# Two of layer 1's three weight matrices made ternary on POOL, and the two additions to x in either order

### Which function is being tuned?

```python
def ternary_quant(w):                 # layer 0: W_up, W_gate, W_down
    scale = mean(abs(w)) + 1e-8
    return clip(round(w / scale), -1, 1) * scale
def _quantize(w):                     # layer 1: w1, w2, w3
    return clip(round(w / (mean(abs(w)) + 1e-8)), -1, 1)

xn = layernorm(x)
x = x + scan(xn) + W_down @ (silu(W_up @ xn) * (W_gate @ xn))     # layer 0
xn = layernorm(x)
x = x + linear_attention(xn) + w3 @ (sigmoid(w1 @ xn) * (w2 @ xn))  # layer 1
```

### What does the change do?

POOL, not DVE, makes w2 and w3 ternary, by the same three operations each, in slots 3 to 20 of the first sequence; DVE keeps w1 in slot 0. POOL has intermediate buffers of its own. The waits on the finished weights follow. The addition of y (the scan's result) and that of the FFN to x may now be issued in either order, as the tables say. Most entries of the tables of all engines are new; they move by 0 to some 15 slots, mostly by 0 to 3.

```diff
+G_WEIGHTS = of((3, 8, 10, 11, 16, 20),
-V_WEIGHTS = of((0, 0, 0, 2, 3, 4, 10, 14, 16),
+V_WEIGHTS = of((0, 0, 0),
-G_ATTN = of((9, 18, 38, 47),
+G_ATTN = of((14, 15, 37, 54),
-V_DOWN = of((34, 38, 66, 69),
+V_DOWN = of((36, 38, 66, 69),
     (35, 38, 66, 69),
-    (36, 38, 64, 68))
+    (35, 40, 66, 68))
-V_ADD_Y = of((19, 36, 49, 65),
-    (18, 33, 51, 66),
-    (18, 33, 49, 65))
+V_ADD_Y = of((17, 38, 49, 65),
+    (19, 33, 50, 67),
+    (18, 33, 50, 68))
...
+        pool_lo, pool_hi = (hid1_raw[:, BT * H + n * (RAW1 // 2):BT * H + (n + 1) * (RAW1 // 2)].bitcast(f16) for n in range(2))
...
             def high1(m, s):
                 act.wait_ge(r1_done, S1 * m + s + 1)
+                if m == 0 and s == 0:
+
+                    act.wait_ge(quant_pool, 2)
...
+            def quantise1(b, i):
+
+                if b:
+                    return
+                n, size = 1 + i // 3, (KC * F1, RAW1)[i // 3]
+                src, q = raw1[:, n, 0:size], (W2_Q, W3_Q)[i // 3]
+                if i == 0:
+
+                    pool.wait_ge(th_read, 4)
+                    pool.wait_ge(quant, 3)
+                if i % 3 == 0:
+                    nc.gpsimd.tensor_scalar(pool_lo[:, 0:size], src, scale_sb[:, 2, 3 + n:4 + n], q, ALU.is_lt, ALU.mult)\
+                        .then_inc(quant_self, 1)
+                elif i % 3 == 1:
+                    nc.gpsimd.tensor_scalar(pool_hi[:, 0:size], src, scale_sb[:, 1, 3 + n:4 + n], q, ALU.is_gt, ALU.mult)\
+                        .then_inc(quant_self, 1)
+                else:
+                    pool.wait_ge(quant_self, 2 * n)
+                    w = (q_w2, q_w3)[i // 3]
+                    nc.gpsimd.tensor_tensor(out=w[:, :, :].rearrange("p k m -> p (k m)"), in0=pool_hi[:, 0:size],
+                                            in1=pool_lo[:, 0:size], op=ALU.subtract).then_inc(quant_pool, 1)
+                    pool.wait_ge(quant_pool, n)
...
+            def y_first(b, k):
+
+                return V_ADD_Y[b][k] <= V_DOWN[b][k]
+
             def add_y(b, k):
                 j, c = k // 2, k % 2
                 dve.wait_ge(red_done, GROUPS * b + 4 * k + 4)
-                if c == 0:
+                if y_first(b, k):
+                    dve.wait_ge(xc_in[(NJ * b + j) % 3], 16 * ((NJ * b + j) // 3 + 1))
+                else:
+                    dve.wait_ge(ffn_added, 4 * b + k + 1)
...
             def to_tokens(m, p):
                 bank = x_bank("tok", m, p)
-                pe.wait_ge(x2_done, 4 * m + (2 if p < 2 else 4))
+                pe.wait_ge(ffn_added, 4 * m + (2 if p < 2 else 4))
+                pe.wait_ge(y_free, 4 * m + (2 if p < 2 else 4))
```

More of the change, by code:

```diff
@@ L62, in of @@
     return first, middle, middle, last
[L65 to L79, removed]
-A_NORM0 = of((-32, -32, 1, 1),
[L81 to L86, removed]
+A_TANH0 = of((1, 4, 6, 6, 11, 14, 21, 27, 29, 30, 33, 35, 41, 50, 55, 59),
+    (0, 5, 8, 12, 13, 20, 24, 28, 31, 38, 43, 44, 47, 50, 56, 60),
+    (0, 5, 8, 12, 13, 20, 24, 28, 31, 36, 43, 45, 47, 51, 57, 58))
+A_GATE0 = of((4, 15, 31, 52),
+    (5, 19, 40, 54),
+    (5, 18, 39, 53))
+A_HIGH0 = of((3, 7, 11, 16, 26, 29, 31, 33, 42, 46, 61, 62),
+    (2, 9, 15, 19, 28, 30, 33, 45, 49, 53, 59, 61),
+    (1, 11, 13, 17, 26, 30, 33, 45, 48, 50, 60, 61))
+A_TANH1 = of((53, 57, 62, 66, 73, 74, 81, 87, 90, 94, 99, 104),
+    (55, 59, 61, 67, 73, 75, 81, 87, 91, 94, 98, 104),
+    (54, 61, 64, 64, 69, 74, 78, 85, 92, 93, 106, 114))
+A_HIGH1 = of((54, 63, 64, 67, 77, 78, 82, 90, 95, 95, 102, 106),
+    (59, 62, 67, 70, 77, 77, 87, 91, 93, 95, 105, 105),
+    (59, 62, 68, 69, 73, 76, 83, 90, 94, 113, 116, 118))
+A_NORM0 = of((-32, -32, 1, 1),
+    (-31, -27, 2, 2),
+    (-30, -29, 1, 1))
+A_PARTS0 = of((-27, -24, 2, 5),
+    (-26, -22, 5, 7),
+    (-26, -22, 5, 12))
+A_LOW = of((-20, 7),
     (-21, 12),
-    (-18, 14))
-A_SP = of((-16, -11, 14, 14),
+    (-21, 15))
+A_SP = of((-16, -11, 9, 17),
     (-17, -12, 15, 17),
[L91 to L94, removed]
+    (-16, -13, 17, 19))
+A_EXP = of((-11, 19),
+    (-11, 22),
+    (-11, 20))
 A_LN = of((-7, 24),
@@ L97 @@
     (-8, 25))
[L98 to L103, removed]
+A_TOK = of((39, 41, 69, 71),
+    (43, 45, 69, 71),
+    (44, 45, 64, 65))
+A_NORM1 = of((45, 45, 73, 74),
+    (47, 47, 73, 73),
+    (47, 47, 72, 72))
 A_PARTS1 = of((46, 48, 76, 77),
     (48, 49, 75, 76),
[L106 to L110, removed]
+    (48, 48, 73, 73))
+A_K = of((51, 54, 58, 60, 79, 81, 84, 86),
+    (51, 55, 58, 60, 78, 80, 85, 87),
+    (50, 56, 57, 59, 77, 80, 83, 88))
+A_KEEP = of((61,),
     (63,),
@@ L113 @@
 A_Q = of((64, 74, 91, 93),
[L114 to L132, removed]
+    (64, 73, 89, 92),
+    (62, 73, 83, 101))
+A_BACK = of((97, 98, 105, 108),
+    (94, 96, 98, 104),
+    (110, 112, 112, 115))
+G_GATE0 = of((7, 24, 35, 55),
+    (6, 26, 44, 58),
+    (10, 23, 43, 56))
+G_LOW0 = of((4, 11, 13, 17, 26, 28, 31, 39, 45, 51, 61, 61),
+    (2, 10, 18, 20, 30, 30, 39, 47, 50, 54, 60, 61),
+    (2, 12, 18, 23, 30, 31, 38, 46, 51, 55, 60, 64))
+G_LOW1 = of((60, 63, 65, 69, 78, 79, 85, 92, 95, 103, 104, 106),
+    (59, 62, 71, 73, 80, 84, 90, 92, 95, 104, 109, 109),
+    (60, 65, 74, 76, 76, 88, 88, 98, 110, 112, 114, 119))
@@ L133 @@
+G_RSTD0 = of((-44, 2),
+    (-34, 1),
+    (-30, -1))
+G_RSTD1 = of((44, 72),
     (47, 73),
-    (45, 73))
+    (47, 74))
 G_PART0 = of((-26, -21, 22, 26),
[L136 to L140, removed]
-G_ATTN = of((9, 18, 38, 47),
+    (-21, -9, 26, 26),
+    (-23, -15, 23, 26))
+G_PART1 = of((48, 49, 76, 78),
+    (52, 52, 77, 79),
+    (51, 54, 79, 82))
+G_WEIGHTS = of((3, 8, 10, 11, 16, 20),
+    (4, 6, 9, 13, 16, 20),
+    (4, 6, 9, 13, 16, 20))
@@ L157 @@
-V_GATE1 = of((54, 61, 63, 67, 74, 76, 82, 89, 92, 96, 101, 106),
-    (56, 60, 63, 69, 75, 76, 86, 90, 92, 96, 100, 106),
-    (55, 62, 66, 72, 72, 83, 86, 86, 100, 113, 123, 136))
-V_DOWN = of((34, 38, 66, 69),
+G_STEP = of((-6, -5, 24, 27),
+    (-7, -4, 26, 34),
+    (-7, 2, 26, 32))
+G_Q = of((73, 75, 92, 96),
+    (68, 80, 91, 92),
+    (65, 85, 88, 107))
+V_GATE0 = of((2, 6, 7, 9, 13, 18, 25, 28, 30, 33, 34, 38, 44, 53, 57, 61),
+    (1, 6, 10, 13, 16, 23, 26, 30, 33, 39, 45, 46, 49, 53, 57, 61),
+    (1, 6, 9, 13, 15, 22, 27, 29, 34, 37, 45, 46, 48, 53, 58, 60))
@@ L161 @@
+V_TIMES0 = of((3, 7, 9, 13, 26, 29, 31, 34, 38, 44, 58, 62),
+    (1, 10, 14, 17, 27, 30, 33, 45, 46, 50, 58, 61),
+    (2, 10, 13, 17, 27, 29, 35, 45, 47, 49, 59, 62))
+V_GATE1 = of((54, 60, 63, 67, 74, 76, 82, 89, 92, 96, 102, 106),
+    (56, 60, 63, 69, 75, 76, 87, 89, 92, 95, 104, 106),
+    (56, 66, 72, 76, 76, 76, 78, 88, 90, 114, 114, 134))
+V_DOWN = of((36, 38, 66, 69),
     (35, 38, 66, 69),
-    (36, 38, 64, 68))
-V_WEIGHTS = of((0, 0, 0, 2, 3, 4, 10, 14, 16),
-    (0, 0, 1, 3, 6, 6, 9, 14, 16),
-    (0, 0, 1, 3, 6, 6, 9, 14, 16))
+    (35, 40, 66, 68))
@@ L166 @@
+V_WEIGHTS = of((0, 0, 0),
+    (0, 0, 1),
+    (0, 0, 1))
 A_SUM0 = of((-48, -48, 0, 0),
-    (-47, -46, -4, -2),
-    (-46, -46, -12, -11))
+    (-47, -44, -3, -2),
+    (-46, -43, -13, -11))
 G_MEAN0 = of((-45, 0),
-    (-44, -3),
-    (-36, -8))
+    (-43, -1),
+    (-35, -6))
 A_SQUARE0 = of((-44, -44, 0, 0),
[L173 to L177, removed]
-A_SQUARE1 = of((43, 43, 72, 72),
-    (46, 46, 71, 72),
-    (46, 46, 67, 67))
-V_ADD_Y = of((19, 36, 49, 65),
-    (18, 33, 51, 66),
-    (18, 33, 49, 65))
@@ L184 @@
-V_OUT = of((101, 108, 112, 118),
[L185 to L195, removed]
+    (-41, -40, 1, 1),
+    (-34, -32, -4, -1))
+G_MEAN1 = of((41, 70),
+    (46, 71),
+    (46, 68))
+A_SQUARE1 = of((43, 43, 72, 72),
+    (46, 46, 72, 72),
+    (46, 46, 68, 68))
@@ L196 @@
+V_ADD_Y = of((17, 38, 49, 65),
+    (19, 33, 50, 67),
+    (18, 33, 50, 68))
+V_OUT = of((101, 108, 112, 118),
+    (104, 108, 112, 118),
+    (138, 141, 142, 149))
+A_STORE = of((106, 109, 115, 127),
+    (103, 107, 119, 122),
+    (118, 124, 132, 144))
+A_SEED = of((0, 21, 38, 49),
+    (4, 21, 37, 52),
+    (4, 20, 35, 52))
+P_CLEAR = of((20, 20, 37, 50),
+    (2, 20, 35, 51),
+    (2, 20, 35, 52))
 V_BLOCKS = of((88,),
     (90,),
-    (91,))
-V_DENS = of((89, 100),
+    (88,))
+V_DENS = of((91, 99),
@@ L200 @@
     (91, 96),
-    (100, 117))
-V_DIV = of((95, 96, 103, 104),
+    (107, 117))
+V_DIV = of((95, 96, 103, 105),
     (94, 96, 99, 102),
-    (112, 112, 124, 132))
+    (111, 115, 122, 132))
 P_REDUCE = 1
[L207 to L222, removed]
-    (48, 49, 73, 76),
-    (48, 50, 78, 78))
@@ L225 @@
[L225 to L239, removed]
+P_U0 = of((1, 3, 4, 5, 13, 15, 21, 23, 25, 28, 31, 33, 36, 47, 54, 57),
+    (-2, 4, 5, 12, 13, 17, 23, 28, 32, 36, 42, 44, 47, 50, 56, 60),
+    (0, 4, 8, 11, 13, 17, 24, 28, 31, 36, 42, 43, 47, 52, 57, 58))
@@ new lines @@
+P_G0 = of((2, 3, 5, 10, 14, 16, 19, 25, 25, 31, 33, 34, 41, 46, 53, 58),
+    (-1, 4, 8, 13, 15, 17, 25, 28, 33, 39, 44, 47, 49, 50, 57, 60),
+    (0, 4, 8, 13, 14, 18, 25, 29, 31, 39, 43, 46, 48, 50, 58, 60))
```

(89 more changed lines are left out.)

### What did one profiled run look like?

The page is one execution under the profiler, slowest core; times in us unless marked ns, Lnnn a source line. Parts: engine busy times, 40 slices in busy tenths (PEclk is TensorE's granted clock), DMA queues, the critical chain, the costliest instruction groups (busy, mean ns, idle before and its releaser), DMA issues.

```text
span 781.8 us, 11044 instructions
## 1 busy us (share of the span) xinstructions
PE 679.9 (87%) x3066; PEld 296.4 (38%) x3066; DVE 640.1 (82%) x836; ACT 581.4 (74%) x1289; POOL 586.5 (75%) x539
## 2 busy tenths in 40 slices
PE   4437559688979899999989999999899999898998
PEld 2111113224424444435424454334335543353573
DVE  3999798999888988889989998889899999972131
ACT  4775676698999965788999875898999747665630
POOL 2577698999879895797979896888988985943231
PEclk9997568889999999999999999999999999999999
DMA  9742246144424250536342524335141615000001
GB/s 323 194 135 59 80 106 137 30 137 104 111 47 111 58 140 19 127 90 150 79 93 74 132 57 92 102 92 151 28 112 55 162 30 132 15 13 1 1 1 54
DMA packets 40770, 71.04 MB, mean 91 GB/s; under 512 B 3907, under 2 KB 10374, under 8 KB 40710
## 3 DMA queue, kind: packets, MB, share of 16 engines
q1 hardware_dynamic: 38406, 66.15, 33.9%
q10 hardware_dynamic: 2304, 4.20, 1.4%
HBM read 32.06 MB, written 4.72 MB: 47 GB/s over the span
## 4 chain that ended last, share of the span: by engine, by line
PE 48%; ACT 19%; issue 12%; DVE 10%; POOL 9%; DMA 1%; ACTq 0%; DVEq 0%; SPq 0%; POOLq 0%
PE pa L1410 13%; POOL b_ring L995 5%; DVE xr L1187 4%; PE y L1492 4%; PE pz L1511 3%; PE px L1624 3%; PE px L1547 3%; PE pz L1507 2%; PE px L1620 2%; PE px L1544 2%; PE pz L1565 2%; ACT junk L686 2%; ACT xr L634 2%; DVE prod L1201 2%; PE px L1597 1%
## 5 line engine op out<-in xcount | busy, mean ns | idle before, releaser
L995 POOL TENSOR_TENSOR b_ring<-dtb,bc 128x512 f32<-128x512 f32 x256 | 323.9, 1280 | 39.3 <-DVE xr L1187 28.5
L634 ACT ACTIVATE xr<-dtb,small 128x512 f32<-128x512 f32 x256 | 176.4, 691 | 38.7 <-DVE prod L1201 29.9
L1187 DVE TENSOR_TENSOR_SCAN xr<-xr,carry,b_ring 128x512 f32<-128x512 f32 x128 | 163.9, 1281 | 13.1 <-ACT xr L634 12.9
L1187 DVE TENSOR_TENSOR_SCAN xr<-xr,b_ring 128x512 f32<-128x512 f32 x128 | 156.6, 1224 | 20.9 <-ACT xr L634 14.6
L1201 DVE TENSOR_TENSOR prod<-xr,bc 128x512 f32<-128x512 f32 x256 | 172.5, 674 | 0.8 <-PE y L1492 0.7
L1410 PE MATMUL pa<-wide,q_w 128*128 128x512 f16 (+1 forms) x384 | 98.1, 388 | 9.4 <-ACT th L668 3.1
L1014 POOL TENSOR_TENSOR hid_raw<-th,hid_raw 128x512 f16<-128x512 f32 (+1 forms) x48 | 55.4, 1157 | 42.2 <-ACT hid_raw L672 42.1
L1492 PE MATMUL y<-prod,small 128*32 128x512 f32 x512 | 74.6, 657 | 6.1 <-DVE prod L1201 6.1
L1410 PE MATMUL pa<-xh,q_up 128*128 128x512 f16 x128 | 51.9, 405 | 25.9 <-DVE th L1207 23.3
L1008 POOL TENSOR_TENSOR hid<-th,hid 128x512 f16<-128x512 f32 x48 | 55.6, 1159 | 23.6 <-ACT hid L659 23.6
L1221 DVE SCALAR_TENSOR_TENSOR th<-th,pa 128x512 f32<-128x512 f32 (+1 forms) x48 | 32.6, 679 | 39.8 <-ACT th L668 20.3
(11 more groups left out here) (199 smaller groups left out, 1254.2 us busy)
## 6 DMA issues: line engine op xcount, KB each, us to landing
bc<-bc_scratch SPq DMA_DIRECT2D x64, 256.0 KB, 3.1
dtb<-dt_sb SPq DMA_DIRECT2D x64, 256.0 KB, 4.3
dtb<-dtu SPq DMA_DIRECT2D x64, 256.0 KB, 4.8
xtok<-in_x_tok SPq DMA_DIRECT2D x8, 512.0 KB, 5.7
xc<-in_x_cm SPq DMA_DIRECT2D x8, 512.0 KB, 6.4
out_cm<-xc ACTq DMA_DIRECT2D x16, 256.0 KB, 2.1
wide<-in_w SPq DMA_DIRECT2D x2, 704.0 KB, 12.0
hid_raw<-in_w_up SPq DMA_DIRECT2D x1, 1024.0 KB, 7.8
```

The lines of the kernel that those rows point to most:

```text
L634: nc.scalar.activation(xr[:, n % RING, :], dtb[:, 0, slot, :], ACT.Exp, scale=a_neg[:, k:k + 1]).then_inc(a_done, 1)
L995: nc.gpsimd.tensor_tensor(out=b_ring[:, n % BRING, :], in0=dtb[:, 1, slot, :], in1=bc[:, 0, nb, :], op=ALU.mult).then_inc(b_done, 1)
L1187: nc.vector.tensor_tensor_scan(out=bank, data0=bank, data1=b_ring[:, n % BRING, :], initial=carry[:, v:v + 1] if j else 0.0, op0=ALU.mult, ...
```

### What were the times without the change?

| what | value |
|---|---|
| time, median of 3 runs | 784.6 us (782.61 to 785.44) |
| profiled execution | 783.38 us |
| its span on the core | 781.8 us |
| PE busy | 679.9 us (87%) |
| DVE busy | 640.1 us (82%) |
| POOL busy | 586.5 us (75%) |
| ACT busy | 581.4 us (74%) |
| mean granted TensorE clock | 0.962 |

### What was expected?

The prediction took the scan's pace on DVE, and the chains through DVE, to set the order in the first sequence. It summed 784.6 - 7.4 (DVE's relief) + 3 (delay from POOL) = 780.2 us, range 771 to 793 us.

### Did it help?

Change in run time: +1.4%.

| what | before | after |
|---|---|---|
| time, median | 784.75 us (782.61 to 785.44, 4 runs) | 795.62 us (792.15 to 799.35, 4 runs) |
| span of the profiled execution | 781.8 us | 790.4 us |
| DVE busy | 640.1 us | 633.1 us |
| POOL busy | 586.5 us | 612.0 us |
| mean granted TensorE clock | 0.962 | 0.959 |

The ratio of the means is 1.0144, with a 95% interval of 1.0092 to 1.0196; by the medians the change is 10.9 us slower. DVE gave up 7.0 us of work and POOL took on 25.5 us.

A forecast was written before the change was run, and what follows sets the result against it.

The forecast's parts named there:

- DVE's operations on two matrices take 7.4 us, and at best these come off the end: First sequence, stretches with DVE 84 to 94% busy: two of three matrices' quantising leaves DVE, at best 7.4 us gained.
- POOL gets some 24 us, estimated from one operation of 1,024 columns at 2.77 us: POOL, first sequence: six operations, 3.8 us for 1,408 columns and 4.2 us for 1,536, against 18.4 us idle.
- Of the overload I take 3 us back from the gain: First sequence: scans waiting for POOL's state input and FFN slots for its low parts cost 3 us.
- The lead of three units hides single operations, not their sum: POOL's lead over DVE, about 7 us, hides single 4 us operations; POOL practically full until slot 20, some 5 us behind.
- The other order of the two additions changes nothing: Additions of y and the FFN: y's slot is at or before the FFN's in every entry, so no effect.
- The other slots are worth nothing: Remaining slot moves, all engines: small, each engine's work unchanged, so given no time.
- The strongest way to the other side, 795 us: POOL's two-function, fp16-output operations cost 6 us each: 36 us on 18.4 us idle, scan waits, 795 us; no separate chance.

### Why was the prediction wrong?

The prediction was 780.2 us (771 to 793); measured were 795.62 us, 10.9 us slower. The main cause has two parts, each enough by itself for a loss of this size. One is POOL's new work of 27.0 us, put where POOL had 18.4 us idle (40 to 120 us), so that the scan waited 9.8 us for POOL where it had not waited for it before. The other is the new slots of all other steps, to which the prediction gave nothing. Most of the loss arises in the first sequence. Six kernels that differ in these two things show it (medians; the kernels in which nobody makes w2 and w3 fill them with a constant):

| who makes w2 and w3 | old slots | new slots |
|---|---|---|
| DVE | 783.3 to 784.8 us (before) | 795.6 us |
| nobody | 779.8 us | 788.1 us |
| POOL | 796.8 us | 795.6 us (the change) |

One way through this table:

| step | time | difference |
|---|---|---|
| before | 783.9 us | |
| w2 and w3 made by nobody, old slots | 779.8 us | -4.0 us |
| the same, all new slots | 788.1 us | +8.3 us |
| POOL makes them: the change | 795.6 us | +7.5 us |

The three differences add up to 11.8 us, as before took 783.87 us beside these runs. By the intervals of the runs the last two are known to some 3 and 5 us (an estimate), so which of them is the larger is not shown. The sizes hold for this order alone. In the old slots POOL's work costs 16.9 us and not 7.5; with DVE making the weights the new slots cost 12.3 us (795.62 against 783.28 us). And whoever moves the work to POOL first loses 13.5 us (796.75 against 783.28 us) and then nothing by the new slots (795.62 us).

- *DVE's operations on two matrices take 7.4 us, and at best these come off the end.* The size was right: DVE's busy time fell by 7.0 us. Taken off alone they brought 4.0 us. Once POOL had its new work, none was to be seen: the scan of unit 28 ended 8.4 us later than before.
- *POOL gets some 24 us, estimated from one operation of 1,024 columns at 2.77 us.* It was 27.0 us: POOL's comparisons took 5.04 us for 1,408 columns and 5.46 us for 1,536, against estimates of 3.8 and 4.2 us; each does a comparison and a product, and the operation from which they were scaled does one function. The differences took 2.85 and 3.11 us. The error was 3 us in the sum. The Trainium skill (GPSIMD Engine Reference, 4.1 Engine selection) calls POOL about twice as slow as DVE with two inputs and near line rate with one; by this trace the operation with one input is the worse one, 5.46 us against 1.01 us on DVE, and that with two inputs 3.11 us against 0.95 to 1.75 us.
- *Of the overload I take 3 us back from the gain.* This is the first step that failed, and it is enough for the miss: with the other steps in their old slots POOL's new work alone gave 796.75 us. By the prediction's own figures 24 us were to go where 18.4 us were idle, and it still credited DVE's 7.4 us and charged 3 us. Measured in place of this -7.4 + 3 us were +13.5 us in the old slots. The scan's pace passed from DVE to POOL, busy 20.0 of 20 us from 80 to 100 us, and DVE's saving was no credit against that. The surplus of work over idle time, 27.0 - 18.4 = 8.6 us, comes near the 8.4 us by which unit 28 was late, but by luck: that lag also holds the new slots and DVE's relief. With the slots held, POOL's work moved unit 28 by 10.3 us in the new slots (from 1.9 us ahead to 8.4 us behind) and by 16.6 us in the old (from 5.5 us ahead to 11.1 us behind). A likely reason is that idle time between dependent steps can't all be used: in the old slots ACT stood 9.9 us once, waiting for a POOL step of the layer norm, and the scan up to 7.6 us for ACT. No run isolates it.
- *The lead of three units hides single operations, not their sum.* The runs agree as far as they go. The comparisons of 5.04 us at 49 and 63 us made no scan wait for POOL; those of 5.46 and 5.47 us, at 76 and 93 us when POOL had no idle time left, were followed by waits of 2.3 and 4.9 us. Cut into pieces of at most 2.0 us, the same work and 2.8 us more made the kernel 5.9 us slower still (801.51 us).
- *The other order of the two additions changes nothing.* By the tables y is still added first everywhere; no run tests it alone, and none needs to.
- *The other slots are worth nothing.* This is the second step that failed: they cost 8.3 us with the weights' work taken off both engines. By unit 64 that pair of kernels was 6.0 us apart. The wait that grew is that of DVE's gate step (the step of layer 0's FFN that uses the tanh) for ACT's tanh, from 1.1 us in 2 waits to 8.0 us in 5 (40 to 140 us); the scan's wait for ACT's decay fell in exchange, from 10.0 to 6.1 us, and DVE was busy 82.2 us there instead of 88.6. DVE works in order, so a gate step that waits for its tanh holds up the scans behind it. Three of these waits, in slots 2, 7 and 13, stand in each of three kernels with new slots (weights made by nobody, DVE or POOL): 2.3 to 3.0, 1.0 to 1.2 and 3.4 us. The gate step in slot 2 was in slot 1 and its tanh had slot 0 instead of 1; that in slot 7 had slot 10. The one in slot 13 did not move. There PE's up-projection moved from slot 12 to 13, by a single slot, and so behind a sum of states that waited 4.98 us for DVE's product. All this is read from the waits and not isolated by a run. Another new slot adds to POOL's peak: the scalings of wq and wkv (1.51 and 2.78 us) moved from slots 9 and 18 to 14 and 15, between two comparisons of 5.5 us, and after the last of these the scan stood 4.86 us.
- *The strongest way to the other side, 795 us.* Its time is that measured, but by luck: it asked for operations of 6 us each, 36 us in all, and there were 27.0 us. With 27.0 us its own sum gives 784.6 + 8.6 - 7.4 = 785.8 us. It too credited DVE's 7.4 us and gave nothing to the slots.

What stays open: which of the new slots costs how much, and what the later sequences' new slots do. The kernel with all new slots and no weights' work lost 3.3 us more from unit 64 to 144 and 2.0 us behind unit 240. Behind unit 240 two others with the new slots lost 1.9 us each, while the change itself gained 1.0 us; no run separates these.

### What carries over to other kernels?

Before work is moved to a less busy engine, set its full cost against that engine's idle time in the very stretch where it goes: here 27.0 us went where 18.4 us were idle, POOL became the bound and DVE's relief counted for nothing. The difference of 8.6 us is only a rough measure: the work moved the scan by 10.3 us with the new slots and by 16.6 us with the old. Price an operation with two functions from a row with two functions, and not by columns from one with a single function. In a hand-placed schedule on in-order engines slots are part of the cost: moving steps, mostly by 0 to 3 slots, cost as much as the moved work, and a table taken in halves (one sequence old, the next new) was slower than either whole (809.46 us). One slot can be enough when it carries a step past one that waits. When two parts of a change are measured, take each alone and both: here either alone cost as much as the two, and one order of taking them apart would have blamed POOL for all of it.

### What did the runs show of the hardware?

A POOL comparison with a product, fp32 in and fp16 out, took 3.6 ns per column (5.04 us for 1,408), and the scaling of fp32 with one function 2.7 ns per column (2.77 us for 1,024). On 8 columns the two-function form still took 0.33 us. Cutting cost little per piece and still showed: 12 further instructions added 2.8 us of POOL time, some 0.24 us each.

TensorE's granted clock was not set by the work of the same stretch alone. From 80 to 100 us TensorE was busy 6.3 us after and 12.2 us before, and the granted clock was 0.58 and 0.59 of full speed, near the lower level of 1.2 GHz. From 60 to 80 us it was 0.83 after with 12.9 us busy and 0.75 before with 14.3 us. Later the kernel with the stalled scan had less: 0.56 against 0.67 from 100 to 120 us (8.3 and 10.2 us busy), and 0.74 against 0.97 from 120 to 140 us (11.7 and 18.1 us busy).

After a stall its price can be read in one place. In slot 13, with new slots and nobody making the weights, TensorE stood 4.98 us for DVE's product. Then the eight matmuls of the sum took 1.94 us and the four of the up-projection 1.9 us; with the old slots, where TensorE had stood 1.2 and 1.5 us before them, the same took 1.06 and 1.0 us. The granted clock of the two stretches was 0.50 and 1.00:

```profile
71.50:76.50 5.00, 4.97 (x16) 1.24 (x16) 1.57 (x2) 1.18 (x3) 1.26 (x2) 0.50 0.72 181
...
68.90:73.00 4.10, 2.90 (x14) 0.74 (x14) 4.10 (x6) 2.33 (x5) 4.06 (x4) 1.00 0.80 155
```

So some 1.8 us of DVE's wait of 3.4 us there is the lower clock (an estimate from these four times). What the clock costs over the whole program no run separates.
